# Batch-norm graph convolutions: row sums by products with one column of ones, and output tiles stored in 4 KB runs

## The chip, the cores and the metric

The kernel runs on one core of a Trainium2 chip. Its engines are TensorE (PE in the rows, with PEld for its weight loads), VectorE (DVE), ScalarE (ACT), GpSimd (POOL) and SyncE (SP), and 16 DMA engines that all queues share. The metric is the device time of one execution in microseconds, lower is better: the median of the runs of this kernel.

## The reference, cut to what matters

Four graph blocks follow each other over 100,000 nodes of 128 features and 50,000 edges, each with a layer norm behind it: three GCN convolutions with batch norm, two EVE convolutions, two SAGE convolutions, and an attention block. All data are float32. The change lies in the first block:

```python
for i in range(L):                        # L = 3
    h = _gcn_conv(h, src, dst, edge_weight, Ws[i], bs[i])   # segment sums of weighted h[src] @ W, plus self loops
    h = h + x0
    if i < L - 1:
        h = jax.nn.relu(h)
    h = _batchnorm(h, gammas[i], betas[i])

def _batchnorm(x, gamma, beta):
    mean = jnp.mean(x, axis=0)                     # over the 100,000 nodes, per feature
    var = jnp.mean(jnp.square(x - mean), axis=0)
    return (x - mean) * jax.lax.rsqrt(var + BN_EPS) * gamma + beta
```

So behind each GCN convolution the kernel needs, per feature, the sum and the sum of squares over all nodes. The batch norm itself is applied as a scale and a shift by whoever reads the stored rows next.

## The kernel before, in words

Nodes are handled in chunks of 1024: a tile of 128 partitions by 8 nodes (T) by 128 features (D), so that a partition's 8 nodes are 4 KB in a row in memory. There are 98 chunks, worked in 49 pairs ("node units"). Edges, sorted by destination, come in 49 chunks of 1024, worked in pairs ("edge units"). A table `ready`, paced at two node pairs for each edge pair, says how many node units follow each edge unit; every engine runs `merged_sweep`, that is, an edge unit and then, in a hardware loop, the node units that the table allows. Each engine executes in the order of its program and waits on semaphores.

- **GpSimd** gathers source rows (L1070, 8 indirect DMAs a chunk) and adds up results into `sums` in memory (L1078, 8 a chunk). It starts the scatter of an edge pair only when VectorE has written `result` (L1399) for it. Four gather buffers and four result buffers let it run ahead of the other engines by about two edge pairs.
- **An edge unit** on TensorE turns the gathered rows (L1119) and multiplies the running sums with the weight (L1129), four halves one after the other; VectorE weighs, scans and writes the result of each half in between.
- **A node unit** on TensorE turns the rows of two chunks (L1187), multiplies the first two of four halves with the weight (L1205), then adds the *previous* pair's tiles to the Gram matrix (`add_gram`, L1626), then multiplies the last two halves (L1205). ScalarE moves the turned rows to SBUF (L1220, L1222), then writes the previous pair's output tiles `y1` (L1652) once their last store has landed and the last Gram products have read them, and issues their store (`store_pair`, L1250). VectorE adds residual and edge sums (L1669) and finishes `acc` (L1683).
- **SyncE** loads the node streams (L1163), fills the next convolution's `sums` with its bias in runs of 512 B (L1170), and loads edge weights (L1301).

`y1` has 129 columns a node: 128 features and a one, set once. A Gram product of a tile with itself (128 columns as weights, 129 moving) thus gives the sums of squares on the diagonal and the row sums in column 128 of `gram`. Because a node takes 129 columns, the store of a chunk reads 8 separate runs of 512 B from each partition:

```python
mm = pe.matmul(self.gram[:, 0:D + 1], self.y1[b][0:rows[b], t, 0:D], self.y1[b][0:rows[b], t, :], start=False, ...
act.dma_start(node_rows(self.out_dram, c, self.sh), out[b][0:self.sh.rows(c), :, 0:D]).then_inc(self.stored[b], 16)
```

`vector_end` turns `gram` into scale and shift when all nodes are in; the next stage starts behind it. In the profile a float32 product with moving data shows as two instructions, a turn as one.

Of the kernel before, what the change touches and what calls it, by code (L numbers as in the profile page):

```python
# [28 lines left out]
P = 128  # L29
D = 128  # L30
# [1555 lines left out]
class GcnNodes:  # L1586
# [3 lines left out]
    def __init__(self, ph, no, scale_shift, next_scale_shift, as_rows):  # L1590
        self.ph, self.no, self.scale_shift, self.next_ss, self.as_rows = ph, no, scale_shift, next_scale_shift, as_rows
        k = ph.k
        self.last = no == 2
        self.weight = k[f"gcn{no}"]
        self.res = "x0" if "x0" in ph.streams else "y"
        if self.res == "y":
            ph.used["y"] = ph.sem("used_y")
        self.res_b = [ph.sb(f"res_b{b}", [P, T, D]) for b in range(2)]
        self.acc = [ph.sb(f"acc{b}", [P, T, D]) for b in range(2)]

        self.y1 = [ph.sb(f"y1{b}", [P, T, D + 1]) for b in range(2)]
        self.scales = [ph.sb(f"scales{b}", [P, T]) for b in range(2)]
        self.small = ph.sb("small", [P, 8])
        self.diag = ph.sb("diag", [P, D])
        self.gram = ph.ps("gram", [P, 512])
        self.ones_set = ph.sem("ones_set")
        self.scales_set, self.added, self.acc_done = ph.sem("scales_set"), ph.sem("added"), ph.sem("acc_done")
        self.gram_done, self.bn_step, self.root_step = ph.sem("gram_done"), ph.sem("bn_step"), ph.sem("root_step")
        self.grants = [(ph.nodes_turned, 2)] + [(ph.used[n], 2) for n in ph.used] + [(s, 16) for s in ph.stored]

    def tensor_start(self, pe):
        pe.wait_ge(self.ones_set, 2)
        zeros = self.ph.k["zeros"]
        pe.matmul(self.gram[:, 0:D + 1], zeros[:, 0:P], zeros[:, 0:D + 1], start=True, stop=False, skip_group_check=True).then_inc(self.gram_done, 1)

# [5 lines left out]
    def add_gram(self, pe, m, rows):  # L1621

        for b in range(2):
            pe.wait_ge(self.ph.finished, 2 * m + b + 1)
            for t in range(T):
                mm = pe.matmul(self.gram[:, 0:D + 1], self.y1[b][0:rows[b], t, 0:D], self.y1[b][0:rows[b], t, :], start=False,  # L1626
                               stop=False, skip_group_check=True)
            mm.then_inc(self.gram_done, 1)

    def tensor_end(self, pe):  # L1630
        last = self.ph.sh.node_chunks - 2
        self.add_gram(pe, self.ph.sh.node_pairs, (self.ph.sh.rows(last), self.ph.sh.rows(last + 1)))
        if self.last:
            pe.wait_ge(self.bn_step, 12)
# [10 lines left out]
    def finish_scalar(self, act, m):  # L1645
        ph = self.ph
        for b in range(2):
# [3 lines left out]
            act.wait_ge(self.gram_done, 2 * m + 1)  # L1651
            act.activation(self.y1[b][0:n, :, 0:D], self.acc[b][0:n, :, :], ACT.Copy if self.last else ACT.Relu).then_inc(ph.finished, 1)  # L1652
        ph.store_before(act, m, self.y1)
# [37 lines left out]
    def vector_start(self, dve):  # L1691
        for b in range(2):
            dve.memset(self.acc[b][:, :, :], 0.0).then_inc(self.acc_done, 1)
            dve.memset(self.y1[b][:, :, D:D + 1], 1.0).then_inc(self.ones_set, 1)

    def vector_end(self, dve):
# [4 lines left out]
        ss, step, gram = self.next_ss, self.bn_step, self.gram  # L1701
        dve.wait_ge(self.gram_done, sh.node_chunks + 3)
        dve.tensor_tensor(self.diag[:, :], gram[:, 0:D], k["ident"][:, :], ALU.mult).then_inc(step, 1)
        dve.tensor_scalar(mean, gram[:, D:D + 1], 1.0 / sh.n, None, ALU.mult).then_inc(step, 1)
        dve.wait_ge(step, 2)
# [14 lines left out]
        if self.last:  # L1720
# [3 lines left out]
            dve.sem_inc(step, 1)  # L1724
            dve.wait_ge(self.gram_done, sh.node_chunks + 5)
            for i in range(2):
# [965 lines left out]
```

## Time and profile before

| | us |
|---|---|
| median of 3 runs | 10869.92 (10861.84 to 10874.02) |
| the profiled execution: span, first to last instruction | 15443.7 |
| the profiled execution: time outside that span | not recorded |
| busy in the profiled span: PE, DVE, ACT, POOL | 7253.9, 6203.1, 4646.1, 7180.1 |

The profiled execution is 1.42 times as long as the timed runs, so the table's span can't be compared with the median as it stands. Durations of single instructions are read from the trace; where time between them is read, the text says which stretch it is from.

In the trace the seven convolutions with node units lie, by GpSimd's first gather, at 895 (first GCN), 2561 (second), 4251 (third), 6501 and 8157 (EVE), 10042 and 11530 us (SAGE); the attention block ends the program.

### The profile page before, as it was taken

Reading aid. Unit: us, or ns where it says so; the run is one execution under the profiler, and the core shown is the slowest. Engines: PE = TensorE matmul, PEld = TensorE weight load, DVE = VectorE, ACT = ScalarE, POOL = GpSimd, SP = SyncE. Lnnn points to the kernel's source line nnn. Section 1 sums busy time; section 2 is a strip of 40 time slices with the busy share of each in tenths; the row PEclk is TensorE's granted clock in tenths of the full one; section 3 lists DMA queues with packets and bytes.
Section 4 is the critical chain, followed back from the end, with each engine's and each line's share of the span. In section 5 each row is a group of like instructions: output and inputs, shape, how many; then the busy total and the mean of one; then the engine's idle time right before and its main releaser. Section 6 shows DMA issues by size and latency. Waiting matters only on the chain. (4 is left out here: it accounts for less than half of the span.)

```text
span 15443.7 us, 165743 instructions
## 1 busy us (share of the span) xinstructions
PE 7253.9 (47%) x36946; PEld 5501.8 (36%) x36947; DVE 6203.1 (40%) x16108; ACT 4646.1 (30%) x8631; POOL 7180.1 (46%) x7582
## 2 busy tenths in 40 slices
PE   1024544454534448854455555533334445445553
PEld 0024444444534444333333333323333333223332
DVE  3333433343434335522222333322223333378887
ACT  1111111111211114422222333412223333266676
POOL 4654444444454441144444444355554444557663
PEclk9987777777767779977777777866666667667776
DMA  6965554666656667644444444545555555233333
GB/s 164 209 154 171 172 167 148 205 200 194 202 176 198 193 194 255 235 142 158 143 166 143 162 160 159 177 144 173 168 171 170 183 177 192 81 104 119 114 114 100
DMA packets 1864962, 2570.76 MB, mean 166 GB/s; under 512 B 255901, under 2 KB 1369141, under 8 KB 1864662
## 3 DMA queue, kind: packets, MB, share of 16 engines
q1 hardware_dynamic: 1134168, 1627.20, 32.9%
q10 hardware_dynamic: 504726, 564.87, 11.2%
q0 software_dynamic: 225792, 375.94, 8.7%
q14 instruction: 216, 1.77, 0.0%
q8 instruction: 60, 0.98, 0.0%
HBM read 1499.55 MB, written 1129.98 MB: 170 GB/s over the span
## 5 line engine op out<-in xcount | busy, mean ns | idle before, releaser
L1078 POOL DMA_INDIRECT sums_gcn<-m_result,m_idx x1176 | 1162.8, 989 | 2311.9 <-DVE m_result L1399 1952.8
L1220 ACT ACTIVATE m_nodeT<-m_n_bank 128x512 f32<-128x512 f32 x980 | 544.3, 597 | 4220.6 <-remote 2400.8
L1626 PE MATMUL m_gram<-m_y 128*128 128x129 f32 (+1 forms) x4800 | 900.6, 336 | 1765.6 <-issue 1462.9
L1683 DVE SCALAR_TENSOR_TENSOR m_acc<-m_n_bank,m_scales,m_res_b 128x128 f32<-128x128 f32 (+1 forms) x2352 | 644.9, 343 | 2569.6 <-remote 1864.2
L1078 POOL DMA_INDIRECT sums_eve<-m_result,m_idx x784 | 762.7, 973 | 1696.8 <-DVE m_result L1515 1470.9
L1187 PE MATMUL m_n_bank<-k_ident,m_in_y 128*128 128x128 f32 x5488 | 895.6, 321 | 1310.0 <-DVE m_z L1772 826.9
L1772 DVE TENSOR_TENSOR m_z<-m_n_bank,m_in_sums 128x512 f32<-128x512 f32 (+1 forms) x784 | 511.9, 687 | 2412.8 <-remote 1300.2
L1626 PEld LDWEIGHTS m_gram<-m_y 128*128 128x128 f32 (+1 forms) x4800 | 801.2, 245 | 1845.4 <-issue 1523.6
L1078 POOL DMA_INDIRECT sums_sage<-m_result,m_idx x784 | 762.7, 973 | 1375.9 <-DVE m_result L1399 1134.3
L1070 POOL DMA_INDIRECT m_rows<-node_rows_a,m_idx x1176 | 1124.4, 956 | 358.5 <-issue 338.1
L1187 PEld LDWEIGHTS m_n_bank<-k_ident,m_in_y 128*128 128x128 f32 x5488 | 754.1, 168 | 1437.8 <-DVE m_z L1772 902.7
L1222 ACT ACTIVATE m_nodeT<-m_n_bank,k_bn 128x512 f32<-128x512 f32 x392 | 285.9, 775 | 1931.9 <-PE m_n_bank L1187 1404.6
L1070 POOL DMA_INDIRECT m_rows<-node_rows_b,m_idx x784 | 749.6, 956 | 247.4 <-issue 231.5
L1205 PE MATMUL m_n_bank<-k_gcn,m_nodeT 128*128 128x128 f32 (+1 forms) x4704 | 696.0, 308 | 95.1 <-issue 64.2
L1201 PE MATMUL m_n_bank<-m_in_x,k_ident 128*128 128x512 f32 (+1 forms) x784 | 476.3, 693 | 558.9 <-ACT m_nodeT L1220 408.0
L1119 PE MATMUL m_e_turn<-k_ident,m_rows 128*128 128x128 f32 x2744 | 488.8, 309 | 483.1 <-DVE m_sums L1582 224.9
L2215 POOL DMA_INDIRECT sums_gat<-g_result,g_idx x392 | 441.0, 1125 | 578.3 <-DVE g_result L2509 465.8
L1205 PEld LDWEIGHTS m_n_bank<-k_gcn,m_nodeT 128*128 128x128 f32 (+1 forms) x4704 | 663.6, 223 | 117.2 <-issue 83.7
L1205 PE MATMUL m_n_bank<-k_self,m_nodeT 128*128 128x128 f32 x3136 | 472.3, 310 | 456.5 <-ACT m_nodeT L1220 396.3
L1205 PEld LDWEIGHTS m_n_bank<-k_self,m_nodeT 128*128 128x128 f32 x3136 | 464.0, 225 | 579.5 <-ACT m_nodeT L1220 405.6
L759 ACT ACTIVATE m_o<-m_z,m_ln_shift,m_ln_scale 128x128 f32<-128x128 f32 x1600 | 626.5, 479 | 94.0 <-DMA node_rows_c<-m_o 46.6
L1129 PE MATMUL m_e_out<-k_gcn,m_sums 128*128 128x128 f32 x2352 | 393.1, 319 | 514.0 <-DVE m_result L1399 423.6
(302 smaller groups left out, 17415.1 us busy)
## 6 DMA issues: line engine op xcount, KB each, us to landing
m_in_sums<-sums_gcn SPq DMA_DIRECT2D x291, 512.0 KB
m_in_y<-node_rows_a SPq DMA_DIRECT2D x291, 512.0 KB
sums_gcn<-k_gcn_b SPq DMA_DIRECT2D x194, 512.0 KB
node_rows_a<-m_y ACTq DMA_DIRECT2D x194, 512.0 KB
m_in_x<-in_x_dram SPq DMA_DIRECT2D x194, 512.0 KB
m_in_y<-node_rows_b SPq DMA_DIRECT2D x194, 512.0 KB
sums_eve<-k_eve_b SPq DMA_DIRECT2D x194, 512.0 KB
m_in_sums<-sums_eve SPq DMA_DIRECT2D x194, 512.0 KB
```

Of the source, the lines that this page charges most:

```text
L759: ins = act.activation(out[0:n, j, :], z[0:n, j, :], ACT.Identity, bias=self.shift[copy][0:n, at:at + 1], scale=self.scale[copy][0:n, at:a ...
L1070: pool.indirect_dma_start(self.rows[b][:, t, :], None, self.table[:, :], bass.IndirectOffsetOnAxis(self.idx[s][:, t:t + 1], 0)).then_inc(s ...
L1078: pool.indirect_dma_start(self.node_sums[:, :], bass.IndirectOffsetOnAxis(self.idx[s][:, T + t:T + t + 1], 0), self.result[b][:, t, :], No ...
L1119: mm = pe.transpose(bank[:, n * P:(n + 1) * P], self.rows[b][:, H * (i % 2) + n, 0:D], self.k["ident"][:, :])
L1187: mm = pe.transpose(self.n_bank[i][:, t * P:t * P + n], self.buf["y"][i // 2][0:n, H * (i % 2) + t, :], self.k["ident"][0:n, 0:n])
L1201: mm = pe.matmul(self.n_bank[i][0:n, :], self.k["ident"][0:n, 0:n], half.rearrange("p t f -> p (t f)"), start=True, stop=False)
L1205: mm = pe.matmul(self.n_bank[i][0:n, t * D:(t + 1) * D], self.nodeT[:, i, t * P:t * P + n], weight[:, :], start=not add, stop=not add or t ...
L1220: act.activation(out, src, ACT.Copy).then_inc(self.n_turn_read, 1)
L1626: mm = pe.matmul(self.gram[:, 0:D + 1], self.y1[b][0:rows[b], t, 0:D], self.y1[b][0:rows[b], t, :], start=False, stop=False, skip_group_ch ...
L1683: ins = dve.scalar_tensor_tensor(out=self.acc[b][0:n, tt, :], in0=ph.node_out(i, n)[:, t, :], scalar=self.scales[b][0:n, tt:tt + 1], in1=s ...
L1772: dve.tensor_tensor(self.z[b][0:n, half, :], ph.node_out(i, n), ph.buf["sums"][b][0:n, half, :], ALU.add).then_inc(ph.n_out_read, 1)
L2215: pool.indirect_dma_start(self.node_sums[:, :], bass.IndirectOffsetOnAxis(self.idx[s][:, T + t:T + t + 1], 0), self.result[b][:, t, :], No ...
```

## The change

`y1` loses its column of ones, so that a partition's 8 nodes are 4 KB in a row in SBUF as well, and the store takes them as one run. The row sums come from four more products a chunk: one column of ones as weights, and 256 columns (two nodes of each partition) moving, added up in row 0 of `gram`, columns 128 to 383. At the end VectorE copies that row to SBUF, and two products of one row with a single one turn it into a column of means.

```diff
-        self.y1 = [ph.sb(f"y1{b}", [P, T, D + 1]) for b in range(2)]
+        self.y1 = [ph.sb(f"y1{b}", [P, T, D]) for b in range(2)]
+        self.sum_row = ph.sb("sum_row", [1, 2 * D])
...
     def tensor_start(self, pe):
-        pe.wait_ge(self.ones_set, 2)
         zeros = self.ph.k["zeros"]
-        pe.matmul(self.gram[:, 0:D + 1], zeros[:, 0:P], zeros[:, 0:D + 1], start=True, stop=False, skip_group_check=True).then_inc(self.gram_done, 1)
+        for i in range(3):
+            mm = pe.matmul(self.gram[:, i * D:(i + 1) * D], zeros[:, 0:P], zeros[:, 0:D], start=True, stop=False, skip_group_check=True)
+        mm.then_inc(self.gram_done, 1)
...
             for t in range(T):
-                mm = pe.matmul(self.gram[:, 0:D + 1], self.y1[b][0:rows[b], t, 0:D], self.y1[b][0:rows[b], t, :], start=False,
-                               stop=False, skip_group_check=True)
+                y = self.y1[b][0:rows[b], t, :]
+                pe.matmul(self.gram[:, 0:D], y, y, start=False, stop=False, skip_group_check=True)
+            for t in range(0, T, 2):
+                mm = pe.matmul(self.gram[0:1, D:3 * D], self.ph.k["ones"][0:rows[b], 0:1],
+                               self.y1[b][0:rows[b], t:t + 2, :].rearrange("p t f -> p (t f)"), start=False, stop=False, skip_group_check=True)
             mm.then_inc(self.gram_done, 1)
...
+        pe.wait_ge(self.row_made, 1)
+        for i in range(2):
+            mm = pe.matmul(self.ph.n_bank[1][:, 0:1], self.sum_row[0:1, i * D:(i + 1) * D], self.ph.k["ones"][0:1, 0:1], start=i == 0, stop=i == 1)
+        mm.then_inc(self.gram_done, 1)
...
-            act.activation(self.y1[b][0:n, :, 0:D], self.acc[b][0:n, :, :], ACT.Copy if self.last else ACT.Relu).then_inc(ph.finished, 1)
+            act.activation(self.y1[b][0:n, :, :], self.acc[b][0:n, :, :], ACT.Copy if self.last else ACT.Relu).then_inc(ph.finished, 1)
...
-            dve.memset(self.y1[b][:, :, D:D + 1], 1.0).then_inc(self.ones_set, 1)
...
+        dve.tensor_copy(self.sum_row[:, :], gram[0:1, D:3 * D]).then_inc(self.row_made, 1)
         dve.tensor_tensor(self.diag[:, :], gram[:, 0:D], k["ident"][:, :], ALU.mult).then_inc(step, 1)
-        dve.tensor_scalar(mean, gram[:, D:D + 1], 1.0 / sh.n, None, ALU.mult).then_inc(step, 1)
+        dve.wait_ge(self.gram_done, sh.node_chunks + 4)
+        dve.tensor_scalar(mean, ph.n_bank[1][:, 0:1], 1.0 / sh.n, None, ALU.mult).then_inc(step, 1)
```

On TensorE, in the loop body of a node unit (`m_gram` is the Gram bank, `m_y` the tiles `y1`, `m_n_bank` the node banks), this stood before from the last turn to the loop's branch:

```order
L1187 MATMUL m_n_bank<-k_ident,m_in_y 128x128 x4
L1205 MATMUL m_n_bank<-k_gcn,m_nodeT 128x128 x8
L1624 ISA
L1626 MATMUL m_gram<-m_y 128x129 x8
L1624 REGISTER_ALU
L1626 MATMUL m_gram<-m_y 128x129 x8
L1205 MATMUL m_n_bank<-k_gcn,m_nodeT 128x128 x8
L915 REGISTER_ALU
```

And this stands there now:

```order
L1187 MATMUL m_n_bank<-k_ident,m_in_y 128x128 x4
L1205 MATMUL m_n_bank<-k_gcn,m_nodeT 128x128 x8
L1626 ISA
L1629 MATMUL m_gram<-m_y 128x128 x8
L1631 MATMUL m_gram<-m_y,k_ones 1x256 x4
L1626 REGISTER_ALU
L1629 MATMUL m_gram<-m_y 128x128 x8
L1631 MATMUL m_gram<-m_y,k_ones 1x256 x4
L1205 MATMUL m_n_bank<-k_gcn,m_nodeT 128x128 x8
L915 REGISTER_ALU
```

Eight products of 256 columns have come in, four behind each chunk's Gram products and all of them ahead of the unit's last eight products with the weight; nothing else on the engine has moved.

On VectorE, at the end of a convolution (`m_sum_row` is the copied row, `m_small` holds mean and variance), the order before was:

```order
L1683 SCALAR_TENSOR_TENSOR m_acc<-m_n_bank,m_scales,m_res_b 84x128 x8
L1703 TENSOR_TENSOR m_diag<-m_gram,k_ident 128x128
L1704 TENSOR_SCALAR m_small<-m_gram 128x1
L1706 TENSOR_REDUCE m_small<-m_diag 128x1
L1707 TENSOR_TENSOR m_small<-m_small 128x1
```

And now it is:

```order
L1692 SCALAR_TENSOR_TENSOR m_acc<-m_n_bank,m_scales,m_res_b 84x128 x8
L1711 COPY m_sum_row<-m_gram 1x256
L1712 TENSOR_TENSOR m_diag<-m_gram,k_ident 128x128
L1714 TENSOR_SCALAR m_small<-m_n_bank 128x1
L1716 TENSOR_REDUCE m_small<-m_diag 128x1
L1717 TENSOR_TENSOR m_small<-m_small 128x1
```

A copy stands ahead of the diagonal, and the mean (L1714) is read from a node bank, so it waits for two products on TensorE that themselves wait for the copy.

## Rows read from the trace of the kernel before

**Rows 1.** The page's head.

```profile
span 15443.7 us, 165743 instructions
```

**Rows 2.** The page's costliest groups: count, busy and mean ns, idle before, releaser.

```profile
L1078 POOL DMA_INDIRECT sums_gcn<-m_result,m_idx x1176 | 1162.8, 989 | 2311.9 <-DVE m_result L1399 1952.8
...
L1626 PE MATMUL m_gram<-m_y 128*128 128x129 f32 (+1 forms) x4800 | 900.6, 336 | 1765.6 <-issue 1462.9
...
L1078 POOL DMA_INDIRECT sums_eve<-m_result,m_idx x784 | 762.7, 973 | 1696.8 <-DVE m_result L1515 1470.9
...
L1078 POOL DMA_INDIRECT sums_sage<-m_result,m_idx x784 | 762.7, 973 | 1375.9 <-DVE m_result L1399 1134.3
...
L2215 POOL DMA_INDIRECT sums_gat<-g_result,g_idx x392 | 441.0, 1125 | 578.3 <-DVE g_result L2509 465.8
```

**Rows 3.** Timeline of GpSimd, second GCN: start, length, [idle before].

```profile
4004.18 0.97 POOL L1078 DMA_INDIRECT sums_gcn<-m_result,m_idx  x1 [0.30 <-issue]
...
4023.59 0.96 POOL L1070 DMA_INDIRECT m_rows<-node_rows_a,m_idx  x1 [0.30 <-issue]
```

**Rows 4.** Timeline of PE, second GCN: a second node unit, an edge unit.

```profile
2891.77 1.50 PE L1187 MATMUL m_n_bank<-k_ident,m_in_y 128*128 128x128 f32 x12
...
2896.20 3.84 PE L1626 MATMUL m_gram<-m_y 128*128 128x129 f32 x32
...
2901.67 0.60 PE L1119 MATMUL m_e_turn<-k_ident,m_rows 128*128 128x128 f32 x4
...
2911.58 1.16 PE L1129 MATMUL m_e_out<-k_gcn,m_sums 128*128 128x128 f32 x8 [0.96 <-DVE m_result L1399]
2914.20 3.17 PE L1187 MATMUL m_n_bank<-k_ident,m_in_y 128*128 128x128 f32 x15 [1.46 <-issue]
```

**Rows 5.** Timeline of PE just before: the first node unit.

```profile
2864.45 4.03 PE L1626 MATMUL m_gram<-m_y 128*128 128x129 f32 x17 [9.74 <-issue]
...
2872.10 0.38 PE L1626 MATMUL m_gram<-m_y 128*128 128x129 f32 x1 [2.59 <-issue]
```

**Rows 6.** Windows of both: PE, PEld, DVE, ACT, POOL, granted clock, DMA share, GB/s.

```profile
2864.40:2889.30 24.90, 8.44 (x32) 7.55 (x33) 2.25 (x8) 0.94 (x1) 14.22 (x16) 0.50 0.50 151
2891.70:2914.20 22.50, 16.07 (x131) 14.44 (x130) 19.31 (x58) 7.70 (x10) 2.96 (x3) 1.00 1.02 346
```

**Rows 7.** Timeline of PE's weight loads in the stage behind the third GCN.

```profile
5949.36 0.19 PEld L847 LDWEIGHTS n_sum<-n_in_x,k_ident 128*128 128x128 f32 x1 [0.24 <-issue]
5949.79 0.19 PEld L847 LDWEIGHTS n_sum<-n_in_x,k_ident 128*128 128x128 f32 x1 [0.24 <-issue]
```

**Rows 8.** Timeline of PE, second GCN, an earlier edge unit.

```profile
2841.18 2.08 PE L1129 MATMUL m_e_out<-k_gcn,m_sums 128*128 128x128 f32 x8 [0.50 <-DVE m_result L1399]
```

**Rows 9.** DMA, 2500 to 4000 us (second GCN): packets, MB, share of 16 engines.

```profile
DMA packets 241035, 284.47 MB, mean 190 GB/s; under 512 B 18771, under 2 KB 192360, under 8 KB 241016
...
q1 hardware_dynamic: 129919, 198.83, 39.5%
q10 hardware_dynamic: 88697, 44.72, 10.1%
q0 software_dynamic: 22400, 40.71, 9.4%
...
m_in_sums<-sums_gcn SPq DMA_DIRECT2D x85, 512.0 KB
```

**Rows 10.** The same, 6600 to 8100 us (first EVE), ScalarE's queue.

```profile
q10 hardware_dynamic: 12902, 47.02, 8.5%
```

**Rows 11.** Timeline at the end of the second and third GCN.

```profile
4237.34 6.22 PE L1626 MATMUL m_gram<-m_y 128*128 128x129 f32 x32 [13.45 <-ACT m_y L1652]
...
5931.85 1.18 PE L1637 MATMUL m_n_bank<-k_ident,k_bn_cols 128*128 128x128 f32 x4 [4.50 <-DVEq L1724]
5933.07 0.29 DVE L1727 COPY k_bn_scale_row<-m_n_bank 128x128 f32<-128x128 f32 x1 [1.33 <-PE m_n_bank L1637]
```

More of the change, by code:

```diff
@@ L1599, in __init__ @@
         self.acc = [ph.sb(f"acc{b}", [P, T, D]) for b in range(2)]
-        self.y1 = [ph.sb(f"y1{b}", [P, T, D + 1]) for b in range(2)]
+        self.y1 = [ph.sb(f"y1{b}", [P, T, D]) for b in range(2)]
+        self.sum_row = ph.sb("sum_row", [1, 2 * D])
+        self.row_made = ph.sem("row_made")
         self.scales = [ph.sb(f"scales{b}", [P, T]) for b in range(2)]
@@ L1605, in __init__ @@
         self.gram = ph.ps("gram", [P, 512])
-        self.ones_set = ph.sem("ones_set")
         self.scales_set, self.added, self.acc_done = ph.sem("scales_set"), ph.sem("added"), ph.sem("acc_done")
@@ L1724, in vector_end @@
             dve.sem_inc(step, 1)
-            dve.wait_ge(self.gram_done, sh.node_chunks + 5)
+            dve.wait_ge(self.gram_done, sh.node_chunks + 6)
             for i in range(2):
```

## The prediction

> **What bounds the kernel now.** I read the page's head first: the profiled span is 15,444 us [rows 1], against a median of 10,870 us, so 4,574 us of that execution are not in the timed runs. Where they sit is told by the costliest groups. GpSimd's scatters stood idle until VectorE had written results for 1952.8 (GCN), 1470.9 (EVE), 1134.3 (SAGE) and 465.8 us (attention), 5,024 us in all [rows 2]; 15,444 - 5,024 = 10,420. If every one of those waits were gone, the program would be 450 us shorter than it is timed. So in the timed runs GpSimd waits for the others at most about a tenth as much, and its own pace sets most of the time.
>
> That pace: a scatter takes 0.97 and 0.30 us pass before the next, a gather 0.96 and 0.30 [rows 3]. A pair of edge chunks is 16 of each, and with the scatters' mean of 0.99 [rows 2] it takes 16 x 1.29 + 16 x 1.26 = 40.8 us. There are 1176 scatters in the three GCN convolutions [rows 2], so 73.5 pairs, 24.5 in each.
>
> Why GpSimd waited in the profile is seen on TensorE: it ran the first 17 Gram instructions of a node unit in 4.03 us and then one every couple of microseconds, waiting for nothing that the profile names [rows 5]; over the three convolutions 1462.9 us of idle time ahead of L1626 are of that kind [rows 2], 20 us a pair. In that window the granted clock was 0.50 (1.2 GHz) [rows 6]. Whatever that is, the 450 us say that most of it isn't in the timed runs, so I take TensorE's time from a stretch without it. A second node unit there ran from 2891.77 to the edge unit at 2901.67, 9.9 us, and the edge unit from there to the next node unit at 2914.20, 12.5 us [rows 4], at the full clock (1.00, 2.4 GHz) [rows 6]. Two node units and one edge unit are 32.3 us. TensorE thus has 8.5 us of slack a pair beside GpSimd's 40.8.
>
> The third candidate is the DMA engines. In the second GCN 85 loads of sums, four a pair, make 21.25 pairs, in which 284.47 MB moved [rows 9]: 13.4 MB a pair. In the clean stretch the 16 engines read as full (1.02) at 346 GB/s [rows 6]. 13.4 MB at that rate are 38.7 us. So three resources stand at 32, 39 and 41 us a pair, in the second and third GCN; the first has a stream less to load and is further from the DMA bound.
>
> **The change part by part.**
>
> *Products with one column of ones (added).* Eight products a node unit, 16 instructions; 32 a pair. No row has one column as weights. The nearest: 512 moving columns follow each other at 5949.79 - 5949.36 = 0.43 us at the full clock [rows 7], so 256 take 0.215; and the Gram instructions of 129 columns follow each other at 3.84 / 32 = 0.12 [rows 4]. Bounds: 0.12 (as if 256 columns under one weight column went like 129) and 0.43 (half the clock). I take 0.215, by the row whose cost is the moving columns: 32 x 0.215 = 6.9 us a pair (3.8 to 13.8). They stand inside the node unit, ahead of its last eight products with the weight; behind them on TensorE wait those products, then VectorE's `acc`, the next unit's turns, and the next edge unit, whose results GpSimd waits for. Shortening the moving side from 129 to 128 columns saves 1 in 129 of 3.84 us, 0.03 us a unit: nothing.
>
> *What that does to a pair.* TensorE's own time goes from 32.3 to 39.2 us, against 40.8. The 39.2 hold only at the full clock. In another edge unit eight products took 2.08 us [rows 8] where they took 1.16 [rows 4]: 0.9 us for a half, 3.7 if all four halves run so, hence 42.9. With the slack gone from 8.5 us to between 1.6 and -2.1, TensorE can no longer make up for any lateness. The pair grows by 0 at one end of that and by 2.1 at the other; I take the middle, 1.05 us, and 73.5 x 1.05 = 77 us. Bounds: 0, and the whole 6.9 (507 us), if TensorE already sets the pace through waits that I can't see in the timed runs.
>
> *Store in 4 KB runs.* ScalarE's queue spent 10.1% of 1500 us on 44.72 MB in runs of 512 B, 3.39 us a MB of all 16 engines [rows 9], and 8.5% of 1500 us on 47.02 MB in 4 KB runs in the first EVE, 2.71 [rows 10]. A pair stores 4 x 0.524 MB, so 1.4 us of DMA time go, 38.7 to 37.3. That is below GpSimd's 40.8 before and after; it is hidden, and I count it at 0 (bound: 49 pairs of the second and third GCN x 1.4 = 69 us, if DMA sets their pace). The Trainium skill ("DMA: Bandwidth & Descriptors", Specifications) puts the smallest transfer that reaches line rate at 512 B, by which the relief would be nothing at all, and the bound 0; the trace differs, 3.39 against 2.71.
>
> *The end of each convolution.* The last pair's Gram products come when GpSimd has finished and nothing else runs: 32 instructions in 6.22 us behind 13.45 us of waiting [rows 11], so near the half-speed pace. Sixteen more instructions at 0.43 are 6.9 us (3.4 at the full clock). Then the copy of the row, two products and the mean: the like round trip, from VectorE's write over four instructions of L1637 back to VectorE, took 1.33 us, a copy 0.29 [rows 11], of which the diagonal covers a part; I take 1.4. All of it is on the path to the next stage, since scale and shift are needed there: 8.3 us each, 25 us for three (14 to 25).
>
> *At nothing:* three products of zeros for one and no wait for the column of ones, at the start, where TensorE waits for the first gathers anyway; ScalarE's write of `y1`, the same elements. If the start had no such cover, it would be two more products of 128 columns, under 1 us.
>
> **The sum.** 77 + 25 = 102 us more. Made within the profiled execution it would be 15,444 + 102 at the least, but its stalls on TensorE would grow with the instructions, so I put the sum on the timed median, 10,870 + 102 = 10,972 us. A difference within 0.2% (22 us) is what a measurement of this kernel could not tell from none.
>
> **The rivals.**
>
> *TensorE becomes the pace (the forecast), 45%:* 10,972, between 10,930 (a pair grows by 0.5) and 11,130 (by 3.2).
>
> *TensorE stays hidden, 20%:* the 1.6 us of slack suffice, GpSimd goes on at 40.8 us, and only the ends remain: 10,870 + 14 to 25, so 10,890. For it: GpSimd's four buffers let it absorb lateness over two pairs. Against it: a slack of 4% on an engine that executes in order and waits several times a unit.
>
> *The DMA relief decides, 17%, the other side:* in the second and third GCN DMA sets the pace of the timed runs, and the lighter stores shorten a pair by 1.4 us: -69 + 25, so 10,826. For it: the engines are full at 346 GB/s in the clean stretch [rows 6], and the 450 us of waits would, spread over 196 pairs of eight convolutions, make 2.3 us a pair, 43.1, for which 38.7 us of DMA with gaps is a candidate. It decides from the point where a pair takes over 40.8 + 1.4 us now for DMA's sake while TensorE stays under that. Against it: 39.2 us on TensorE leave little of the gain. By the Trainium skill's line rate this rival would give 10,895 instead.
>
> *TensorE already sets the pace, 13%:* part of the idle time before L1626 is in the timed runs too, or the clock is at its lower level: then each pair pays in full, 6.9 us, 507 + 25, so 11,402; at the lower clock 13.8 us, 11,909. Against it: with 60 us and more a pair, as in the profile, the three convolutions alone would not fit into the median.
>
> Something else has 5%.
>
> **How the numbers follow.** The likeliest is 10,972. A range that leaves out 2 in 10 reaches from 10,820, the DMA case, to 11,250, a pair growing by 4.8 us, and leaves out the last case. Faster by over 0.2% is the DMA case: 0.17. Within 0.2%: half of the hidden case, and the small overlap of the forecast and the DMA case with it: 0.14. Slower: 0.69.
>
> **What would show it.** In the profile after, the new products should follow each other at 0.21 to 0.22 us in clean stretches, and a clean node unit should take 13.3 us instead of 9.9; ScalarE's queue should show about 2.7 us a MB; at the ends some 8 us more should lie between the last GpSimd scatter and the next convolution. The prediction is wrong if the products run much faster than their columns, if TensorE's lateness is absorbed by GpSimd's buffers, or if the timed runs contain much more of TensorE's idle time than I allow.

## The result

The changed kernel takes 10,949.97 us in the median (10,940.78 to 10,959.96, 4 runs), the kernel before, run beside it, 10,865.88 (10,860.51 to 10,874.02, 4 runs): a ratio of 1.0075, interval 1.0061 to 1.0090, 84 us slower. The forecast was 10,972, 102 us slower.

Two profiles are needed to see where the 84 us sit, since the one of before had 4.5 ms of stalls in it. The kernel before was profiled once more (`e1_before_again` below); that execution has none of them. First its page: the head, the queue that fetches instructions (number, MB, share; it is needed at the very end), and costliest groups in the columns of [rows 2]:

```profile
span 10907.1 us, 165743 instructions
...
q14 instruction: 216, 1.77, 0.0%
...
L1078 POOL DMA_INDIRECT sums_gcn<-m_result,m_idx x1176 | 1162.9, 989 | 433.3 <-issue 350.0
...
L1626 PE MATMUL m_gram<-m_y 128*128 128x129 f32 (+1 forms) x4800 | 693.7, 309 | 349.6 <-ACT m_y L1652 348.1
```

And the page of the changed kernel:

```profile
span 10938.7 us, 170588 instructions
...
q14 instruction: 225, 1.84, 0.1%
...
L1078 POOL DMA_INDIRECT sums_gcn<-m_result,m_idx x1176 | 1172.3, 997 | 463.9 <-issue 349.2
...
L1629 PE MATMUL m_gram<-m_y 128*128 128x128 f32 (+1 forms) x4800 | 620.0, 283 | 63.5 <-ACT m_y L1661 57.4
...
L1631 PE MATMUL m_gram<-m_y,k_ones 128*1 128x256 f32 (+1 forms) x2400 | 567.8, 379 | 0.0
```

Against [rows 2], GpSimd's scatters stand idle for 433 us and not 2,312, 350 of it the 0.30 us between one instruction and the next; the 1,463 us of "issue" ahead of L1626 are gone. So the first step of the prediction, that these stalls aren't in the timed runs and that GpSimd paces the convolutions, holds. After the change those 433 us are 464: some 30 us more of waiting in 73.5 pairs and three ends. TensorE has 568 us of new work, and 286 us of the waits ahead of its Gram products have gone into it.

The pairs didn't grow. GpSimd in the second GCN, changed kernel, timeline (start, length, idle before), to be held against [rows 3]:

```profile
2571.47 0.97 POOL L1078 DMA_INDIRECT sums_gcn<-m_result,m_idx  x1 [0.30 <-issue]
...
2577.94 0.96 POOL L1070 DMA_INDIRECT m_rows<-node_rows_a,m_idx  x1 [0.30 <-issue]
```

TensorE in the same stretch, against [rows 4]: the second node unit of a pair, the edge unit, the next node unit.

```profile
2564.18 1.50 PE L1187 MATMUL m_n_bank<-k_ident,m_in_y 128*128 128x128 f32 x12
...
2568.61 2.05 PE L1629 MATMUL m_gram<-m_y 128*128 128x128 f32 x16
2570.59 1.89 PE L1631 MATMUL m_gram<-m_y,k_ones 128*1 128x256 f32 x8
...
2578.09 0.60 PE L1119 MATMUL m_e_turn<-k_ident,m_rows 128*128 128x128 f32 x4
...
2588.02 1.16 PE L1129 MATMUL m_e_out<-k_gcn,m_sums 128*128 128x128 f32 x8 [0.96 <-DVE m_result L1399]
2590.15 1.96 PE L1187 MATMUL m_n_bank<-k_ident,m_in_y 128*128 128x128 f32 x16 [0.97 <-issue]
```

A new instruction takes 1.89 / 8 = 0.236 us, a node unit 13.9 us in place of 9.9 (13.3 were forecast), the edge unit 12.1. TensorE is now level with GpSimd: 2 x 13.9 + 12.1 = 39.9 us, and the pair from 2550.20 to 2590.15 took just that, the next one 41.5.

Where the time went is best seen in stretches cut by GpSimd's first and last instructions in the timelines. A convolution's stretch runs from its first gather to that of the next; its end, from its last gather to the next one's first.

| us | before, again | changed |
|---|---|---|
| gathers of the three GCN convolutions | 959, 964, 961 | 960, 963, 963 |
| ends of the first and second | 95.3, 101.8 | 113.3, 118.2 |
| first, second, and third with the norm behind it | 1054.4, 1065.3, 1627.6 | 1073.4, 1081.3, 1645.6 |
| the three together | 3747.3 | 3800.3 |
| attention, first to last scatter | 1759.1 | 1788.5 |

The three convolutions lose 53 us, some 50 of it at their ends (18, 16 and 16), and the attention stage, in which the change has no line, loses 29. That is 82 us beside the 84 of the timed runs, nearer than the profiles can tell: the EVE and SAGE stages between them took 4388 us before and 4378 in the change, and 4373 to 4395 over all profiles, in no order that goes with the kernels. In the four other profiles below that keep the convolutions as they were (runs 6, 9, 10 and 11), the three together took 3738 to 3757 (the mean of all five is 3747), so a difference under 10 us in this table's sum says nothing.

### The profile page after: what moved, and what is told of

Read it like the earlier page. It is cut to its first block and busy times, and to the rows that moved or that the text cites. A ratio compares the mean times of both kernels' runs of the same rounds, so it can differ in the third digit from the quotient of the medians.

```text
span 10938.7 us, 170588 instructions
## 1 busy us (share of the span) xinstructions
PE 7205.1 (66%) x39370; PEld 5206.3 (48%) x39371; DVE 6196.0 (57%) x16105; ACT 4620.6 (42%) x8631; POOL 7244.8 (66%) x7582
## 5 line engine op out<-in xcount | busy, mean ns | idle before, releaser
L1187 PE MATMUL m_n_bank<-k_ident,m_in_y 128*128 128x128 f32 x5488 | 826.9, 308 | 767.4 <-DMA m_in_y<-node_rows_c 381.4
L1187 PEld LDWEIGHTS m_n_bank<-k_ident,m_in_y 128*128 128x128 f32 x5488 | 703.5, 159 | 854.1 <-issue 676.2
L1119 PE MATMUL m_e_turn<-k_ident,m_rows 128*128 128x128 f32 x2744 | 513.2, 320 | 496.6 <-DVE m_sums L1582 174.7
L1119 PEld LDWEIGHTS m_e_turn<-k_ident,m_rows 128*128 128x128 f32 x2744 | 393.4, 167 | 626.3 <-DVE m_sums L1582 176.6
L1629 PE MATMUL m_gram<-m_y 128*128 128x128 f32 (+1 forms) x4800 | 620.0, 283 | 63.5 <-ACT m_y L1661 57.4
L1949 POOL DMA_INDIRECT degree<-deg_deg_slot,deg_place_slot x392 | 455.9, 1163 | 302.1 <-DVE deg_deg_slot L2026 191.4
L1629 PEld LDWEIGHTS m_gram<-m_y 128*128 128x128 f32 (+1 forms) x4800 | 563.3, 193 | 154.4 <-ACT m_y L1661 85.3
L1205 PE MATMUL m_n_bank<-k_gcn,m_nodeT 128*128 128x128 f32 (+1 forms) x4704 | 593.8, 280 | 0.0
L1205 PEld LDWEIGHTS m_n_bank<-k_gcn,m_nodeT 128*128 128x128 f32 (+1 forms) x4704 | 554.6, 193 | 64.3 <-issue 64.3
L1631 PE MATMUL m_gram<-m_y,k_ones 128*1 128x256 f32 (+1 forms) x2400 | 567.8, 379 | 0.0
```

The costliest lines, as they stand in the source:

```text
L1119: mm = pe.transpose(bank[:, n * P:(n + 1) * P], self.rows[b][:, H * (i % 2) + n, 0:D], self.k["ident"][:, :])
L1187: mm = pe.transpose(self.n_bank[i][:, t * P:t * P + n], self.buf["y"][i // 2][0:n, H * (i % 2) + t, :], self.k["ident"][0:n, 0:n])
L1205: mm = pe.matmul(self.n_bank[i][0:n, t * D:(t + 1) * D], self.nodeT[:, i, t * P:t * P + n], weight[:, :], start=not add, stop=not add or t ...
L1629: pe.matmul(self.gram[:, 0:D], y, y, start=False, stop=False, skip_group_check=True)
L1631: mm = pe.matmul(self.gram[0:1, D:3 * D], self.ph.k["ones"][0:rows[b], 0:1], self.y1[b][0:rows[b], t:t + 2, :].rearrange("p t f -> p (t f) ...
L1949: pool.indirect_dma_start(self.dram["degree"][:, :], bass.IndirectOffsetOnAxis(self.place_slot[s][:, t:t + 1], 0), self.deg_slot[b][:, t:t ...
```

## The experiments

Ratios are to runs of the kernel before on the same chip. Those runs had medians of 10,875 to 10,907 us; what differs is the start (the first gather at 882 to 889 us or at 915 to 933), so times from different chips aren't subtracted. GCN and attention below are the stretches of the table.

### 1. The kernel before, once more (`e1_before_again`)

> The kernel before, unchanged, for a second profile. Forecast as written (each pair of edge chunks grows because TensorE becomes the pace): GpSimd's gathers of a GCN convolution take about 14 us less from first to last than the 960 to 963 us after the change. Theory of the drain (TensorE is now about as slow as GpSimd, falls behind as far as the buffers allow, and the lateness is paid once, when the gathers end): first to last gather is within 5 us of after, but from the last gather to the next convolution's first it takes about 25 us less than the 113 to 118 us of after. Theory of the ends alone: only the 8 us behind the last scatter differ.

10,908.89 us, beside a median of 10,906.43. The rows stand above.

### 2. The store alone (`e2_store_only`)

```diff
-                pe.matmul(self.gram[:, 0:D], y, y, ...)
-            for t in range(0, T, 2):
-                mm = pe.matmul(self.gram[0:1, D:3 * D], self.ph.k["ones"][0:rows[b], 0:1], ...)
+                mm = pe.matmul(self.gram[:, 0:D], y, y, ...)
```

> The change without the products of 256 columns; the row sums, and with them the batch norm's mean, are left out. Forecast and drain: the loss is gone, 10,860 to 10,880 us, the ends about 2 us each above before for the copy and the two products. If the DMA relief is worth something in the pairs: 10,800 to 10,850. If the store itself caused the loss: 10,930 to 10,950.

Ratio 1.0020 (1.0010 to 1.0029). GCN 3735.8, 11 us under the mean of the five profiles with the old convolutions, 2 under the lowest and 21 under the highest of them: a gain of the store of 2 to 21 us, against the 69 of the bound. Yet the kernel is slower than before (22 us by the ratio), for its attention stage took 1789.8 us, 31 more. That was the first sign that the 29 us there come from something that this kernel shares with the change, and not from the products.

### 3 and 4. Half and twice the products (`e3_half_products`, `e4_double_products`)

```diff
-            for t in range(0, T, 2):
+            for t in range(0, T, 4):          # e3
+            for t in [0, 2, 4, 6] * 2:        # e4
```

> Two products of 256 columns a chunk instead of four; half of the row sums are left out. TensorE has 3.4 us less a pair. Drain: TensorE keeps up with GpSimd again, most of the loss goes, 10,870 to 10,900 us. A cost in proportion to the products: 10,905 to 10,915, the middle between before and after. Ends alone: 10,935.

> Eight products of 256 columns a chunk instead of four, so that the row sums come out doubled. TensorE has 6.9 us more a pair and is clearly the pace: forecast and drain, 6 to 7 us for 73.5 pairs, 11,390 to 11,470 us. A cost in proportion to the products, as from before to after: 11,035. Ends alone: 10,970.

Half: 1.0034 (1.0022 to 1.0046), GCN 3749.4, ends 102.7 and 105.1, attention 1789.8. Twice: 1.0491 (1.0475 to 1.0507), GCN 4259.0, gathers 1068, 1086 and 1084. So 0, 2, 4 and 8 products a chunk give GCN 3736, 3749, 3800 and 4259 us. From 4 to 8 that is 459 / 73.5 = 6.2 us a pair, the ends included, of the 32 x 0.236 = 7.6 that TensorE gets more. The group of GpSimd's scatters on the page of the run with 8 shows what now stops it:

```profile
L1078 POOL DMA_INDIRECT sums_gcn<-m_result,m_idx x1176 | 1170.3, 995 | 908.4 <-DVE m_result L1399 551.2
```

With 8 products GpSimd's scatters wait 551 us for results. With 4 they wait for them almost only behind the last gathers, 105 us of the 464 on the page (the lines stand further down): the change stands just below the point where TensorE takes over the pace of the pairs.

### 5 and 6. VectorE's instructions in their old places, and 13 later (`e5_after_placed`, `e6_before_shifted`)

On VectorE the change drops two settings of ones and adds one copy in each convolution, so that everything behind the third stands three instructions earlier in its stream. The two runs move that stream by instructions that do nothing but raise a semaphore nobody waits for: one a convolution in the change, 13 in one place in the kernel before.

```diff
         dve.tensor_copy(self.sum_row[:, :], gram[0:1, D:3 * D]).then_inc(self.row_made, 1)
+        dve.sem_inc(self.added, 1)
```

> The change whole, with one VectorE instruction that only raises a semaphore added at the end of each convolution (three in all), so that VectorE's instructions behind them stand as many places into its stream as in the kernel before. Placement theory (the attention stage, whose code is the same, loses 29 us because VectorE's instructions there stand three places earlier, which makes each jump back of its loop dearer): the attention stage's gathers take about 1759 us again (1788 in the change), the ratio is about 1.005, some 29 us less than the change. Rival, the attention stage is slower for another reason (what the stages before it leave behind, the bigger stores, the memory's layout): nothing changes, ratio about 1.0075, attention stage 1788 us.

> The kernel before with 13 VectorE instructions that only raise a semaphore added once, at the end of the last convolution: VectorE's stream behind them is shifted by 13 places, and nothing else is changed. Placement theory in the form that the shift within a group of 16 instructions decides (13 later is 3 earlier by that count): the attention stage goes from 1759 to about 1788 us, ratio 1.0027. If placement counts in another way than by groups of 16, or not at all: ratio 1.000, attention stage 1759 us, and the first of these two is then told apart by the run with the three added instructions.

The change with the three: attention 1760.4 us, ratio 1.0054 (1.0040 to 1.0068), GCN 3794.7. Before with the 13: attention 1760.6, 1.0002 (0.9992 to 1.0011). Three idle instructions give the 29 us back. The 13 do nothing, so the place doesn't count by groups of 16, in which 13 later would be 3 earlier. The place is one jump: VectorE's timeline where its loop in the attention stage starts over, first the kernel before, then the change, then the change with the three.

```profile
9797.36 1.23 DVE L673 TENSOR_TENSOR g_z<-g_z,g_x 128x1024 f32<-128x1024 f32 x1
9800.53 0.15 DVE L2461 COPY g_top<-g_top 128x1 f32<-128x1 f32 x1 [1.95 <-issue]
```

```profile
9809.10 1.23 DVE L673 TENSOR_TENSOR g_z<-g_z,g_x 128x1024 f32<-128x1024 f32 x1
9815.68 0.15 DVE L2471 COPY g_top<-g_top 128x1 f32<-128x1 f32 x1 [5.35 <-issue]
```

```profile
9840.34 0.15 DVE L2472 COPY g_top<-g_top 128x1 f32<-128x1 f32 x1 [1.99 <-issue]
```

The loop's last instruction is L673, its first L2461 (L2471, L2472). VectorE waits for nobody there, and stands 5.35 us in place of 1.95; over the nine jumps of each profile the gaps are 5.0 to 5.5 and 1.9 to 2.2. In this stage GpSimd does wait for VectorE's results (155 us ahead of its scatters on the page of before, 191 on that of the change), so each of the nine jumps back costs the program 29.4 / 9 = 3.3 us: every second pair of the loop takes 79.9 us in place of 76.7, the others 73 to 74 in both.

### 7. The products without the lighter store (`e7_products_512`)

```diff
-        self.y1 = [ph.sb(f"y1{b}", [P, T, D]) for b in range(2)]
+        self.y1 = [ph.sb(f"y1{b}", [P, T, D + 1]) for b in range(2)]
...
-            act.activation(self.y1[b][0:n, :, :], self.acc[b][0:n, :, :], ...
+            act.activation(self.y1[b][0:n, :, 0:D], self.acc[b][0:n, :, :], ...
```

> The change, but the output tiles keep their 129 columns (the last unused) and are stored in 512 B runs as before; the products of 256 columns read across the gap. It takes the relief of the store out and leaves the products in. Drain theory (GpSimd sets the pace of the pairs, transfers are hidden, the products are paid for where each convolution drains): as the change, ratio 1.0065 to 1.0085, the three convolutions with their norms within 10 us of the change. Rival, the 4 KB store gives something back at the point where TensorE and GpSimd are level: 1.4 us a pair at most, so up to 100 us more than the change, ratio 1.009 to 1.017.

Ratio 1.0092 (1.0077 to 1.0108), GCN 3820.0, 20 us over the change and 25 over run 5; the gathers of the second and third convolution took 972 and 973 us in place of 963. By this profile the store gives back some 20 us, so the rival holds at the low end of its range, far from 100. The timed runs don't tell it from the change (1.0092 beside 1.0075, and the intervals overlap), and beside the 2 to 21 us of run 2 it is not shown that the store counts for more with the products than without them. Eight of the new instructions took 1.89 us here too. The queues in 2200 to 2900 us, the kernel before, the change, this run (packets, MB, share of 16 engines; q10 is the stores, q1 mostly loads):

```profile
q1 hardware_dynamic: 107620, 163.50, 66.1%
q10 hardware_dynamic: 72411, 36.51, 17.3%
```

```profile
q1 hardware_dynamic: 107187, 162.07, 71.0%
...
q10 hardware_dynamic: 9878, 35.94, 12.6%
```

```profile
q1 hardware_dynamic: 106998, 161.52, 69.4%
q10 hardware_dynamic: 70720, 35.66, 16.9%
```

The stores cost 700 x 0.173 / 36.51 = 3.32 us a MB before and 2.45 in 4 KB runs. But the engines read as full either way: what the stores leave, the loads take (66.1 to 71.0%) for the same bytes in the same time. A queue's share of time is no measure of what the stage would gain without it.

### 8. The sums on VectorE (`e8_vector_sums`)

```diff
+    def add_total(self, dve, m, b, n):
+        dve.wait_ge(self.totalled, 2 * m + b + 2)
+        dve.tensor_tensor(self.total[0:n, :, :], self.total[0:n, :, :], self.y1[b][0:n, :, :], ALU.add).then_inc(self.totalled, 1)
```

> The 4 KB store and no products of 256 columns: VectorE adds each output tile to a running sum (one add of 128x1024 a chunk, about 1.2 us by the adds of that size in the profile, so some 5 us a pair of VectorE's idle time), folds it once a convolution, and one product with a column of ones gives the sums. Everything of the reference is computed. Drain theory: the convolutions take what they take with the store alone (11 us less than before), so a ratio of 0.998 to 1.003, by what the attention stage does (1759 to 1790 us). Rival, VectorE is late then and holds the gathers or the products up: 50 us or more above the kernel before, ratio over 1.005, with the gathers of a convolution above 965 us.

Ratio 1.0076 (1.0062 to 1.0090), GCN 3833.3, gathers 995, 985 and 979, attention 1760.4. The rival's number, but not its mechanism: GpSimd is not held up by waits, its own instructions have become longer. Groups of this run, GpSimd in 2200 to 2900 us:

```profile
L1078 POOL DMA_INDIRECT sums_gcn<-m_result,m_idx x269 | 280.4, 1043 | 82.1 <-issue 80.9 <-DMA sums_gcn<-m_result,m_idx 0.9 <-DVE m_result L1399 0.3
L1070 POOL DMA_INDIRECT m_rows<-node_rows_a,m_idx x257 | 257.0, 1000 | 73.8 <-issue 73.8
```

The same groups in the same stretch of the kernel before (`e1_before_again`):

```profile
L1078 POOL DMA_INDIRECT sums_gcn<-m_result,m_idx x272 | 269.6, 991 | 82.9 <-issue 81.1 <-DMA sums_gcn<-m_result,m_idx 1.8
L1070 POOL DMA_INDIRECT m_rows<-node_rows_a,m_idx x270 | 263.6, 976 | 77.5 <-issue 75.3 <-DMA sums_gcn<-m_result,m_idx 1.2 <-PE m_e_turn L1119 0.6
```

And run 8's new add, 2300 to 2900 us:

```profile
L1698 DVE TENSOR_TENSOR m_total<-m_total,m_y 128x1024 f32<-128x1024 f32 x58 | 70.9, 1222 | 20.1 <-DVE m_acc L1688 12.9 <-PE m_n_bank L1205 5.5 <-ACT m_y L1656 1.6
```

A scatter went from 991 to 1043 ns and a gather from 976 to 1000. 16 x (52 + 24) ns are 1.2 us a pair, 89 us over 73.5 pairs, and GCN is 86 us longer. It is not the store: run 2, which has that store and no add, has 990 ns a scatter on its page, run 8 1035. VectorE was busy for 528 of those 700 us in place of 462. The Trainium skill ("GPSIMD Engine Reference", Specifications) has the two engines share their way into SBUF, with contention for VectorE instructions that have two SBUF inputs, as this add has; the trace agrees in direction, and no run here tells that cause from others.

### 9, 10 and 11. The place alone, in the kernel before (`e9_before_three_fewer`, `e10_before_unrolled`, `e11_before_253_later`)

```diff
 # e9: one of the two settings of ones moves to GpSimd
-            dve.memset(self.y1[b][:, :, D:D + 1], 1.0).then_inc(self.ones_set, 1)
+            if b == 0:
+                dve.memset(self.y1[b][:, :, D:D + 1], 1.0).then_inc(self.ones_set, 1)
...
+                pool.memset(nodes.y1[1][:, :, D:D + 1], 1.0).then_inc(nodes.ones_set, 1)
 # e10: VectorE's loop of the attention stage
-        with eng.Fori(2, full // 2) as q:
-            step(0, q)
-            step(1, q)
+        with eng.Fori(1, full // 4) as r:
+            for h in range(2):
+                step(0, 2 * r + h)
+                step(1, 2 * r + h)
 # e11: start of the last convolution
+        if self.last:
+            for i in range(253):
+                dve.sem_inc(self.added, 1)
```

> The kernel before, with one of the two columns of ones of each convolution set by GpSimd in place of VectorE: VectorE's stream is three instructions shorter ahead of the attention stage, as in the change, and nothing else of the change is in it. Placement theory: the attention stage's gathers and scatters take about 1788 us in place of 1760, ratio 1.002 to 1.0035. Rival (the three instructions of the earlier run cured it by something else than their count): attention stage 1760 us, ratio 1.000.

> The kernel before, with VectorE's loop of the attention stage written out twice, so that it jumps back 5 times in place of 10. If a jump back costs what the longer one of two neighbouring pairs shows (76.7 against 73.5 us), 5 jumps fewer give about 16 us: attention stage about 1744 us, ratio about 0.9985. Rival: the longer pair is not VectorE's jump but another engine's loop (theirs stay as they are), or the new place of the loop's top is a dear one: attention stage 1755 to 1775 us, ratio 1.000 to 1.0015.

> The kernel before, with 253 VectorE instructions that only raise a semaphore added at the start of the last convolution, where VectorE waits for the first gathers anyway: the attention stage's code stands 253 places later, which is 3 earlier by any count of 8 to 256 places. If what counts is the place within blocks of such a size: attention stage about 1788 us, as with three fewer. If it is not: 1760 us. The added instructions themselves cost at most the 253 by some 0.05 us, 13 us, behind GpSimd's gathers or not: ratio 1.000 to 1.004.

Three fewer: attention 1789.7, ratio 1.0027 (1.0017 to 1.0037), with the convolutions as before (3742.9). 253 later: attention 1789.6, ratio 1.0032 (1.0021 to 1.0042). So the unchanged stage can be made 29 us slower by its place alone, and 253 later is as dear as 3 earlier, as it would be if the place counted by a size that divides 256 and, by run 6, is over 16. The 253 added instructions lie 0.093 us apart in the trace, 24 us in all and not the 13 of the expectation, and cost nothing that shows: GCN is 3749.5. Written out twice: attention 1748.4, ratio 0.9981 (0.9972 to 0.9990), faster than both kernels. In the profile that is 10.7 us (the ratio says 10 to 30) for five jumps fewer (four in place of nine), 2.1 each, which is the gap at the jump in the profile of before and not the 3.2 between neighbouring pairs that the expectation went by. The remaining jumps cost the same (timeline of that run):

```profile
10038.53 0.15 DVE L2467 COPY g_top<-g_top 128x1 f32<-128x1 f32 x1 [1.92 <-issue]
```

### 12. No products in the tail (`e12_no_tail_products`)

```diff
+        tail = isinstance(scattered[0], int) and scattered[0] >= ph.sh.edge_pairs // 2
-        ph.multiply_nodes(pe, m, self.weight, lambda: self.add_gram(pe, m, (P, P)))
+        ph.multiply_nodes(pe, m, self.weight, lambda: self.add_gram(pe, m, (P, P), not tail))
...
-            for t in range(0, T, 2):
+            for t in range(0, T, 2) if sums else ():
...
-        self.add_gram(pe, self.ph.sh.node_pairs, (self.ph.sh.rows(last), self.ph.sh.rows(last + 1)))
+        self.add_gram(pe, self.ph.sh.node_pairs, (self.ph.sh.rows(last), self.ph.sh.rows(last + 1)), False)
```

> The change with the three added VectorE instructions (so that the attention stage is as before), and without the products of 256 columns of the chunks that come behind the last but one gathers of each convolution (some 12 of 100 chunks; the row sums of these are left out). Drain theory (the pairs grow by nothing while GpSimd sets the pace, and what is paid are the products of the chunks that are left when it has done): the stretches from a convolution's last gather to the next one's first go back from 113 and 118 us to about 96 to 105, the three convolutions with their norms take 35 to 50 us less than in the change, ratio 1.000 to 1.0025. Rival (each pair of chunks grows a little, or TensorE falls behind over the whole convolution): an eighth of the loss goes, 6 us, ratio 1.004 to 1.006.

2208 of the 2400 instructions are left, so 8 of 100 chunks a convolution went without, not the 12 that the expectation gives. Ratio 1.0010 (1.0001 to 1.0019) against 1.0054 of run 5, whose code it otherwise is: 48 us by the timed runs (30 to 66 by their intervals); GCN 3770.1 against 3794.7, 25 us by the profiles, and 30 against the change, where 35 to 50 were expected. An eighth of the loss would have been 6, an 8% share 4. Dropping the products only where GpSimd has done its gathers takes back half of the loss or more. How much more stays open between the two numbers: one profile is no better than 10 us, and the ends are still 103.4 and 107.5. Of the six rounds of Gram products behind each last gather, two kept the new instructions.

## Why the prediction came out right, and where it didn't

The number was close by luck, because three errors nearly cancelled: 77 us for the pairs were nothing that stands out of the spread (2 us in the gathers), 25 us for the ends were 50, and 29 us that nobody forecast came from another stage.

**GpSimd paces, TensorE has 8.5 us of slack.** Shown, by the second profile of before and by the row of products in runs 2 to 4: up to half of them cost within the spread of the profiles, twice as many cost nearly in full. The size fits too: the 8 products a chunk of run 4 are 15.1 us a pair on TensorE and made GCN 512 us longer than in the kernel before, 7.0 a pair, which leaves some 8 us that were hidden.

**The products, 0.215 us each, 6.9 us a pair.** Right in kind, 0.236 and 7.6 us measured. 128 columns under 128 weight columns take 2.05 / 16 = 0.13, so the price does follow the moving columns.

**A pair grows by 1.05 us, 77 us in all.** This step failed: the forecast let TensorE's lateness pass on to GpSimd in every pair. I took a point between "no effect" and 2.1 us because an engine without slack can't make up for lateness. But being late costs nothing as long as GpSimd finds its results ready, and over 24.5 pairs it did: the gathers of all three convolutions took the same time to within 2 us. The mechanism that won is the rival "TensorE stays hidden", which had 20%; its price, the ends, was what was wrong with it.

**The ends, 8.3 us each.** Right place, half the size: 50 / 3 = 17. The working counted the last pair's products and the row step. In the trace of the change six rounds of Gram products come after the last gather of each convolution, those of five node units and the last pair's: twelve stretches of 1.89 us and more. In the kernel before it is five rounds, in two of the convolutions with a part of a sixth: the lateness that cost nothing in the pairs, half a node unit to a whole one, is worked off here. Windows of the second GCN's end, split at the last scatter, in the columns of [rows 6]; first the kernel before, then the change, then run 12:

```profile
2940.00:3016.60 76.60, 55.05 (x399) 52.17 (x398) 36.37 (x122) 20.60 (x26) 39.02 (x40) 0.87 0.84 266
3016.60:3041.80 25.20, 6.26 (x32) 6.07 (x32) 11.55 (x48) 2.12 (x2) 0.51 (x4) 0.63 0.36 108
```

```profile
2919.10:3007.00 87.90, 76.29 (x519) 60.75 (x520) 42.39 (x141) 24.83 (x32) 39.87 (x40) 0.92 0.74 246
3007.00:3037.30 30.30, 15.21 (x77) 10.36 (x74) 12.00 (x48) 2.11 (x2) 0.48 (x4) 0.74 0.30 91
```

```profile
2913.40:2994.50 81.10, 66.96 (x488) 58.57 (x488) 42.20 (x140) 25.05 (x32) 39.80 (x41) 0.92 0.79 268
2994.50:3020.90 26.40, 8.94 (x42) 8.39 (x42) 11.96 (x48) 2.11 (x2) 0.51 (x4) 0.58 0.33 105
```

TensorE has 30 us more to do between the last gather and the next convolution's first (91.5 against 61.3); its waits swallow about half, and the end grows by 16.4. Behind the last scatter, where the forecast looked for 8 us, there are 4 to 5, and the rest lies ahead of it, where GpSimd's last scatters wait for results that stand in line behind the products of the units left over. GpSimd's three waits in these windows, before and in the change:

```profile
2969.04 0.97 POOL L1078 DMA_INDIRECT sums_gcn<-m_result,m_idx  x1 [8.49 <-DVE m_result L1399]
...
3006.76 0.97 POOL L1078 DMA_INDIRECT sums_gcn<-m_result,m_idx  x1 [17.52 <-DVE m_result L1399]
...
3040.76 0.46 POOL L1057 COPY m_idx<-k_edge_idx 128x16 int32<-128x16 int32 x3 [24.12 <-POOLq L106]
```

```profile
2956.77 0.97 POOL L1078 DMA_INDIRECT sums_gcn<-m_result,m_idx  x1 [16.80 <-DVE m_result L1399]
...
2997.14 0.97 POOL L1078 DMA_INDIRECT sums_gcn<-m_result,m_idx  x1 [19.66 <-DVE m_result L1399]
...
3036.22 0.46 POOL L1057 COPY m_idx<-k_edge_idx 128x16 int32<-128x16 int32 x3 [29.21 <-POOLq L106]
```

The two waits for results come to 26 us before and 36 in the change. Three waits in TensorE's timeline, two of before (compare the second with [rows 11]) and the last of the change:

```profile
2953.61 6.09 PE L1626 MATMUL m_gram<-m_y 128*128 128x129 f32 x32 [6.91 <-ACT m_y L1652]
...
3028.34 6.26 PE L1626 MATMUL m_gram<-m_y 128*128 128x129 f32 x32 [13.44 <-ACT m_y L1652]
```

```profile
3018.55 3.78 PE L1629 MATMUL m_gram<-m_y 128*128 128x128 f32 x16 [9.16 <-ACT m_y L1661]
3022.26 3.08 PE L1631 MATMUL m_gram<-m_y,k_ones 128*1 128x256 f32 x8
```

Of the last pair the first eight new instructions took 3.08 us, 0.39 each, near the 0.43 of the forecast; the next eight took 1.89 again, 1.6 times as fast. The granted clock was 0.54 over the first 6.7 us behind the 9.16 of waiting, and 1.00 behind these.

**The store at nothing.** Right for the sum to within some 20 us: 2 to 21 by run 2, some 20 by the one profile of run 7. The rival that made it decide, at 69 us, is refuted. The rate came out at 2.45 us a MB where 2.7 was forecast, and here too runs of 512 B are dearer (3.32). That goes against the rule of the Trainium skill ("DMA: Bandwidth & Descriptors", Specifications) that the prediction weighed: by their packets' time stores did get cheaper, and the relief is small because the loads take up what they leave and GpSimd sets the pace.

**TensorE already sets the pace.** Refuted by run 3; run 4 is what that world would have looked like.

**Nothing for the rest of the program.** This was not even a step, and it is worth 29 of the 84 us.

## What to carry to other kernels

Slack beside a pacing engine is spent without a trace inside the steady part and paid for at each drain, the stretch in which the pacing engine has no new work and waits for what the others still have in hand: count every unit that is still to be done when the pacing engine's run of steady work ends (here at the last gather), and multiply by the number of drains. When a change adds or drops instructions on an engine, look in the second trace at the stages that it doesn't touch before explaining the total, because a hardware loop's price can depend on where its top falls. And undo each part of a change by itself: here the products, the store and the place of a loop in another stage were three things of 10 to 50 us in one difference of 84.

## What the hardware showed

**A jump back fetches instructions, and three places decide whether it waits for one fetch or two.** The rows of the instruction queue stand on the two pages at the head of this part: 216 fetches in the kernel before, 225 in the change and also 225 in run 9, which shares only the shift with it, nine more for nine jumps; 206 in run 10 with five jumps fewer. Around single jumps, 9797 to 9801 us of before and 9809 to 9816 of the change:

```profile
q14 instruction: 1, 0.01, 0.7%
```

```profile
q14 instruction: 2, 0.02, 0.7%
```

One fetch and a gap of 1.95 us there, two and 5.35 here. The kernel before makes a second fetch soon after too (9797 to 9804 us hold two), but VectorE is at work again by then. Over a whole turn of the loop it is one more, of before (9650.3 to 9800.5 us) and of the change (9661.8 to 9815.7):

```profile
q14 instruction: 10, 0.08, 0.2%
```

```profile
q14 instruction: 11, 0.09, 0.2%
```

The gaps of all nine jumps are 1.9 to 2.2 us in the kernel before and in runs 5, 6, 8 and 12, and 5.0 to 5.6 in the change and in runs 2, 9 and 11. The Trainium skill ("Runtime: NRT & Kernel Launch", Instruction fetch mechanics) says that instructions come in blocks of 256, sequentially, and that a taken branch to outside the two blocks held stalls for a fetch. The traces agree that a jump fetches, and the places are in line with a period that divides 256. Whether a loop within reach is free of it they don't tell: VectorE's loop of some 410 instructions fetched at every jump, and in run 8, with the short gaps at VectorE's jumps, the queue shows only 171 fetches, without a run that tells whose are missing. 1.77 MB / 216 = 8.2 KB a fetch is half of the 16 KiB that the Trainium skill gives for a block there. A reading that fits all runs is that in the dear place the loop's top stands on the last instructions of a block, so that the next block is waited for as well. It was inferred from five places (3 earlier and 253 later dear; as before, 13 and 54 later, run 8, cheap), and no run moved the top between these.

**VectorE's load lengthens GpSimd's indirect transfers** (run 8): 991 to 1043 ns a scatter, with no further wait in the records. On an engine that paces, that is 86 us.
